# Row-wise exponentials with a later factor, redistributed weight transposes and spare matmuls in a dynamic-convolution network

### What is the reference?

```python
pf = relu(x @ W1.T + b1) @ W2.T + b2                  # B,H,W,32
mask = softmax((pf @ mask_token.T) over all pixels of an image)   # 8 masks
mwf = (mask.sum(0)[..., None] * pf).sum(axis=(1, 2))  # 32 numbers per image
conv_w = (mwf @ Wh.T + bh).reshape(B, 32, 32, 3, 3)   # filters of each image
xp = quick_gelu(x @ Wd.T + bd)
xc = conv3x3(xp, conv_w)                              # own filters per image
out = quick_gelu(xc) @ Wu.T + bu + x
```

### What does the change do?

In the convolution layers the exponentials take each row's own maximum. A second, small exponential of (row maximum - common maximum) gives a factor for each row, by which the row's sum and its share of the weight are multiplied. The transposes of `Wh` are issued in pieces of 3, 3, 3, 4 and 11 turns between the softmax steps, the first piece ahead of the transposed maximum. The hyper matmuls go before the fold of the next block's bias and signal each half; the filter transposes signal each half too. Between the two layers the fourth up product goes between the relu and the front matmuls of image 0's second half. In the drain of the last attention block TensorE issues four spare matmuls of 256 columns, whose result nothing reads.

```diff
...
                 attend(k, 2)
                 for s in range(SLOTS):
                     weigh(k, s)
+            if k == QUADS and from_image:
+                keep_warm(4, banks[2])
             if prev:
                 xn2_transposed(k - 1)
             if k == QUADS and to_image:
...
 
 
 SOFTMAX_PE = ("logits", "max_t", "top_back", "sum")
-SOFTMAX_DVE = ("row_max", "top", "top_wide", "minus_top", "inv_sum", "share")
+SOFTMAX_DVE = ("row_max", "top", "top_wide", "below_top", "part", "inv_sum", "share")
 
 
 def steps_to(steps, name, n):
...
 
     @block.tensor
     def _(pe):
+        def wait_for_half(n, b, h):
+            pe.wait_ge(up_added, ADDS * (n - 1) + UNITS * b + GROUP * (h + 1))
+
         def both(n, b, h):
-            if n > 0:
-                pe.wait_ge(up_added, ADDS * (n - 1) + UNITS * b + GROUP * (h + 1))
+            wait_for_half(n, b, h)
             features.relu_on_pe(pe, relu_ps, n, b, h)
             features.front_on_pe(pe, front_ps, n, b, h)
 
...
         def turn_max(n):
             pe.wait_ge(softmax_dve, steps_to(SOFTMAX_DVE, "row_max", n))
             pe.wait_ge(front_done, IMAGES * HALVES * (n + 1))
-            pe.transpose(max_t_ps, row_max[:, :], ident[:, :]).then_inc(softmax_pe, 1)
+            pe.transpose(max_t_ps, minus_row_max[:, :], ident[:, :]).then_inc(softmax_pe, 1)
 
         def spread_top(n):
             pe.wait_ge(softmax_dve, steps_to(SOFTMAX_DVE, "top_wide", n))
...
                       ).then_inc(softmax_pe, 1)
 
         def add_sums(n):
-            pe.wait_ge(exp_done, n + 1)
-            pe.matmul(sum_ps, weights.mask_sums[:, :], row_sum[:, :], start=True, stop=True).then_inc(softmax_pe, 1)
+            pe.wait_ge(softmax_dve, steps_to(SOFTMAX_DVE, "part", n))
+            pe.matmul(sum_ps, weights.mask_sums[:, :], part[:, :], start=True, stop=True).then_inc(softmax_pe, 1)
 
         def spread_weight(n):
             pe.wait_ge(softmax_dve, steps_to(SOFTMAX_DVE, "share", n))
...
                                  start=h == 0, stop=h == HALVES - 1)
             last.then_inc(features_done, 1)
 
-        def turn_hyper(n, j):
-            use = BANKS_OF_TURNS * n + j
-            if use == 0:
-                pe.wait_ge(weights.hyper_loaded, DMA * LAYERS)
-            if j > 1:
-                pe.wait_ge(wh_copied, use - 1)
-            for slot, i in enumerate(turns(j)):
+        def turn_hyper(n, first, end):
+            for i in range(first, end):
+                j, slot = divmod(i, TURNS_OF_BANK)
+                if n == i == 0:
+                    pe.wait_ge(weights.hyper_loaded, DMA * LAYERS)
+                if j > 1 and slot == 0:
+                    pe.wait_ge(wh_copied, BANKS_OF_TURNS * n + j - 1)
                 for c in range(GROUP):
                     last = pe.matmul(turned_ps[j % 2][group(c), slot * OUTPUTS:(slot + 1) * OUTPUTS],
                                      w_hyper[:, n, GROUP * i + c, 0:DOWN], ident[0:OUTPUTS, 0:OUTPUTS],
                                      start=True, stop=True)
-            last.then_inc(wh_turned, 1)
+                if i + 1 == turns(j).stop:
+                    last.then_inc(wh_turned, 1)
 
         def hyper(n):
             pe.wait_ge(mwf_done, n + 1)
...
                     outputs = wh_t[:, :, :].rearrange("p (j t) o -> p j t o", t=GROUP)[:, JS * i:JS * (i + 1), c, :]
                     last = pe.matmul(unit_ps[i][group(c), 0:JS * OUTPUTS].rearrange("p (j o) -> p j o", o=OUTPUTS),
                                      mwf[:, :], outputs, start=True, stop=True)
-            last.then_inc(hyper_done, 1)
+                last.then_inc(hyper_done, 1)
 
         def turn_filters(n):
             for i in range(HALVES):
...
                 for j in range(JS):
                     last = pe.transpose(unit_ps[HALVES + i][0:OUTPUTS, j * P:(j + 1) * P], hyper_t[:, i, j, :],
                                         ident[:, :])
-            last.then_inc(hyper_turned, 1)
+                last.then_inc(hyper_turned, 1)
 
         def convolve(n, b, g):
             use = use_of(n, b, g)
...
             last.then_inc(conv_done, 1)
 
         def layer(n):
+            turn_hyper(n, 0, 3)
             turn_max(n)
-            turn_hyper(n, 0)
+            turn_hyper(n, 3, 6)
             spread_top(n)
-            turn_hyper(n, 1)
+            turn_hyper(n, 6, 9)
             add_sums(n)
-            turn_hyper(n, 2)
+            turn_hyper(n, 9, 13)
             spread_weight(n)
-            turn_hyper(n, 3)
-            turn_hyper(n, 4)
+            turn_hyper(n, 13, TURNS)
             pool_features(n)
+            hyper(n)
             if n == 0:
                 last.fold_beta2(pe, relu_ps)
             else:
                 last.fold_beta1(pe, relu_ps)
-            hyper(n)
             turn_filters(n)
             first, second, third, fourth = order(n)
             convolve(n, *first)
...
                 up(pe, n, *third)
                 pe.wait_ge(last.folded, 2)
                 both(n + 1, 0, 0)
-                both(n + 1, 0, 1)
+                wait_for_half(n + 1, 0, 1)
+                features.relu_on_pe(pe, relu_ps, n + 1, 0, 1)
                 up(pe, n, *fourth)
+                features.front_on_pe(pe, front_ps, n + 1, 0, 1)
                 both(n + 1, 1, 0)
                 both(n + 1, 1, 1)
                 logits(n + 1)
...
             features.front_on_act(act, front_ps, n, b, h)
 
         def exp(n):
-            act.wait_ge(softmax_dve, steps_to(SOFTMAX_DVE, "minus_top", n))
-            act.activation(weight[:, :], logit_ps[:, 0:UNIT], ACT.Exp, bias=minus_top[:, :],
+            act.wait_ge(softmax_dve, steps_to(SOFTMAX_DVE, "row_max", n))
+            act.activation(weight[:, :], logit_ps[:, 0:UNIT], ACT.Exp, bias=minus_row_max[:, :],
                            accum_out=row_sum[:, :]).then_inc(exp_done, 1)
+
+        def factor_of_row(n):
+            act.wait_ge(softmax_dve, steps_to(SOFTMAX_DVE, "below_top", n))
+            act.activation(factor[:, :], below_top[:, :], ACT.Exp).then_inc(exp_done, 1)
 
         def copy_hyper(n, j):
             act.wait_ge(wh_turned, BANKS_OF_TURNS * n + j + 1)
             if n > 0:
-                act.wait_ge(hyper_done, n)
+                act.wait_ge(hyper_done, HALVES * n)
             these = turns(j)
             act.activation(wh_t[:, these.start:these.stop, :],
                            turned_ps[j % 2][:, 0:len(these) * OUTPUTS].rearrange("p (i o) -> p i o", o=OUTPUTS),
                            ACT.Copy).then_inc(wh_copied, 1)
 
         def copy_filters(n):
-            act.wait_ge(hyper_done, n + 1)
+            act.wait_ge(hyper_done, HALVES * (n + 1))
             act.activation(hyper_t[:, 1, :, :].rearrange("p j o -> p (j o)"), unit_ps[1][:, 0:JS * OUTPUTS], ACT.Copy
                            ).then_inc(hyper_copied[1], 1)
 
...
             for b, h in features.order(n)[IMAGES if n == 0 else 0:]:
                 both(n, b, h)
             exp(n)
-            for j in range(BANKS_OF_TURNS):
+            copy_hyper(n, 0)
+            factor_of_row(n)
+            for j in range(1, BANKS_OF_TURNS):
                 copy_hyper(n, j)
             copy_filters(n)
             for b, g in order(n):
...
         def statistics(n):
 
             dve.wait_ge(softmax_pe, steps_to(SOFTMAX_PE, "logits", n))
-            dve.tensor_reduce(row_max[:, :], logit_ps[:, 0:UNIT], AX.X, ALU.max).then_inc(softmax_dve, 1)
+            dve.tensor_reduce(minus_row_max[:, :], logit_ps[:, 0:UNIT], AX.X, ALU.max, negate=True
+                              ).then_inc(softmax_dve, 1)
             dve.wait_ge(softmax_pe, steps_to(SOFTMAX_PE, "max_t", n))
-            dve.tensor_reduce(top[...], max_t_ps.rearrange("p (b u m) -> p b m u", b=IMAGES, u=UNITS), AX.X, ALU.max,
-                              negate=True).then_inc(softmax_dve, 1)
+            dve.tensor_reduce(top[...], max_t_ps.rearrange("p (b u m) -> p b m u", b=IMAGES, u=UNITS), AX.X, ALU.min
+                              ).then_inc(softmax_dve, 1)
             dve.wait_ge(softmax_dve, steps_to(SOFTMAX_DVE, "top", n))
             dve.tensor_copy(top_wide[...], top[...].unsqueeze(2).to_broadcast([1, IMAGES, UNITS, MASKS])
                             ).then_inc(softmax_dve, 1)
             dve.wait_ge(softmax_pe, steps_to(SOFTMAX_PE, "top_back", n))
-            dve.tensor_copy(minus_top[:, :], top_ps).then_inc(softmax_dve, 1)
+            dve.tensor_tensor(below_top[:, :], top_ps, minus_row_max[:, :], ALU.subtract).then_inc(softmax_dve, 1)
+            dve.wait_ge(exp_done, 2 * (n + 1))
+            dve.tensor_tensor(part[:, :], row_sum[:, :], factor[:, :], ALU.mult).then_inc(softmax_dve, 1)
             dve.wait_ge(softmax_pe, steps_to(SOFTMAX_PE, "sum", n))
             dve.reciprocal(inv_sum[:, :], sum_ps).then_inc(softmax_dve, 1)
             dve.wait_ge(softmax_dve, steps_to(SOFTMAX_DVE, "inv_sum", n))
```

(12 more changed lines are left out.)

### What did one profiled run look like?

One profiled execution on the slowest core, in us unless ns is written; L12 is line 12 of the kernel. 1 busy time (PEld: TensorE's weight loads), 2 busy tenths in 40 slices (PEclk: granted clock), 3 DMA queues, 4 the chain that ended last, 5 costly groups with the idle time before them and its releaser, 6 DMA issues.

```text
span 483.3 us, 15674 instructions; the slowest of 8 cores (478.6 to 483.3 us)
## 1 busy us (share of the span) xinstructions
PE 451.7 (93%) x6451; PEld 316.0 (65%) x6451; DVE 353.3 (73%) x1252; ACT 313.1 (65%) x538; POOL 287.0 (59%) x413
## 2 busy tenths in 40 slices
PE   6789999999997999898988988999999999999986
PEld 4366677767675676544343466777777777777764
DVE  7878777897749877224543899888888888888851
ACT  1367777778775777463352366777777777778851
POOL 5558688755545642145094469777777777766320
PEclk9899999999999999899999999999999999999997
DMA  6414800000000000034061000000000000000000
GB/s 137 131 13 89 176 6 3 1 3 1 1 3 3 1 3 2 1 91 120 5 171 37 1 3 1 15 14 16 14 14 16 14 15 14 15 14 17 14 14 25
DMA packets 15322, 14.93 MB, mean 31 GB/s; under 512 B 10160, under 2 KB 14036, under 8 KB 14932
## 3 DMA queue, kind: packets, MB, share of 16 engines
q1 hardware_dynamic: 11884, 11.08, 9.2%
q0 software_dynamic: 1536, 2.50, 2.1%
q10 hardware_dynamic: 1832, 0.37, 0.5%
HBM read 6.38 MB, written 2.41 MB: 18 GB/s over the span
## 4 chain that ended last, share of the span: by engine, by line
PE 78%; DVE 11%; POOL 4%; issue 3%; ACT 1%; DMA 1%; ACTq 0%; POOLq 0%; DVEq 0%
PE bank L567 15%; PE bank L577 11%; PE bank L522 6%; PE bank L425 6%; PE bank L512 6%; PE bank L499 5%; PE bank L487 4%; PE bank L543 4%; PE bank L470 4%; PE bank L477 4%; PE bank L1585 3%; PE bank L534 2%; PE bank L1185 2%; POOL last_rstd L772 1%; PE bank L1415 1%
## 5 line engine op out<-in xcount | busy, mean ns | idle before, releaser
L780 POOL TENSOR_TENSOR first_prob<-first_prob,first_row_max 128x512 f32<-128x512 f32 (+1 forms) x39 | 38.7, 993 | 41.5 <-DVE first_row_max L934 41.2
L780 POOL TENSOR_TENSOR last_prob<-last_prob,last_row_max 128x392 f32<-128x392 f32 x48 | 40.7, 851 | 23.4 <-DVE last_row_max L934 23.4
L772 POOL TENSOR_TENSOR last_rstd<-last_moments,minus_half 98x8 f32<-98x8 f32 (+1 forms) x19 | 27.7, 1457 | 36.9 <-DVE last_moments L880 36.9
L567 PE MATMUL bank<-last_xn_t,last_w 128*128 128x392 f32 x96 | 43.1, 539 | 1.2 <-ACT last_xn_t L673 1.2
L772 POOL TENSOR_TENSOR first_rstd<-first_moments,minus_half 128x8 f32<-128x8 f32 (+2 forms) x17 | 22.2, 1308 | 34.9 <-DVE first_moments L880 34.9
L567 PE MATMUL bank<-first_xn_t,first_w 128*128 128x512 f32 (+1 forms) x78 | 40.3, 608 | 1.0 <-ACT first_xn_t L673 1.0
L803 POOL TENSOR_SCALAR last_xn<-last_x_all,last_moments,last_rstd 98x96 f32<-98x96 f32 x56 | 39.9, 722 | 1.5
L1686 POOL DMA_DIRECT2D conv_down<-conv_front x48 | 23.7, 503 | 27.0 <-ACT conv_front L1210 26.8
L577 PE MATMUL bank<-last_w,last_hid_t 128*98 128x96 f32 x384 | 37.4, 254 | 0.0
L577 PEld LDWEIGHTS bank<-last_w,last_hid_t 128*98 128x98 f32 x384 | 35.2, 169 | 2.2 <-issue 0.7
L724 ACT ACT_TABLE_LOAD x27 | 34.6, 1283 | 0.5
(11 more groups left out here) (225 smaller groups left out, 1177.4 us busy)
## 6 DMA issues: line engine op xcount, KB each, us to landing
conv_down<-conv_front SPq DMA_DIRECT2D x48, 50.8 KB, 2.5
conv_down<-conv_front POOLq DMA_DIRECT2D x48, 50.8 KB, 2.2
conv_w_hyper<-L_Wh SPq DMA_DIRECT2D x2, 1188.0 KB, 11.3
y<-last_y SPq DMA_DIRECT2D x16, 147.0 KB
first_x_all<-x SPq DMA_DIRECT2D x1, 1392.0 KB, 8.0
first_x_all<-x SPq DMA_DIRECT2D x1, 768.0 KB, 6.6
first_w<-L_w ACTq DMA_DIRECT2D x2, 144.0 KB
last_w<-L_w SPq DMA_DIRECT2D x2, 144.0 KB
```

The lines of the kernel that those rows point to most:

```text
L567: pe.matmul(by_token(h_bank[i], n), w1[:, i * P:(i + 1) * P], xn2_t[:, 0:n, :, :], start=True, stop=True).then_inc(h_done, 1)
L772: last = pool.tensor_tensor(rstd[:, norms, 0:n], moments[:, 5, norms, 0:n], minus_half[0:TOKENS, norms, 0:n], ALU.pow)
L780: pool.tensor_tensor(logits, logits, row_max[:, s, 0:2 * n].unsqueeze(2).to_broadcast([P, 2 * n, N]), ALU.subtract).then_inc(sub_done, 1)
```

### What were the times without the change?

| | |
|---|---|
| median of 3 runs | 485.27 us (484.13 to 486.10) |
| time of the profiled execution | 485.33 us |
| span of its slowest core (core 0) | 483.3 us |
| spans of the 8 cores | 478.6 to 483.3 us |
| mean granted TensorE clock of core 0 | 0.986 |
| PE busy | 451.7 us (93%) |
| DVE busy | 353.3 us (73%) |
| ACT busy | 313.1 us (65%) |
| POOL busy | 287.0 us (59%) |
| chain that ended last, by engine | PE 78%, DVE 11%, POOL 4%, issue 3% |

### Faster or slower?

The kernel now needs 1.2% less time.

| | before | after |
|---|---|---|
| median | 485.27 us | 479.35 us |
| profiled execution | 485.33 us | 479.35 us |
| span of its slowest core | 483.3 us (core 0) | 477.6 us (core 7) |
| spans of the 8 cores | 478.6 to 483.3 us | 474.6 to 477.6 us |
| PE busy | 451.7 us (93%) | 450.9 us (94%) |

The ratio is 0.9878 (95% interval 0.9860 to 0.9896): 5.92 us less. One execution of the changed kernel took 498.94 us and one of the last experiment 499.08 us, with two cores of one die at a granted clock of 0.93; the ratios leave both out.

What follows compares the result with a forecast made beforehand. TensorE was taken as the last wait in most of the changed stretch; convolution 3.0 us and drain 2.1 us sum to 5.1 us, from 485.27 to 480.2 us, between 478.2 and 483.2.

Steps and rivals of the forecast that it cites:

- The convolution, forecast 3.0 us: Convolution layers: 1.15 us less in each of two layers plus 0.7 us in the turn between them, 3.0 us.
- softmax and pooling: Each convolution layer: share matmul 0.75 us earlier, less what the pooling does not hide, counted as 0.65 us.
- hyper matmuls, fold and filters: Each layer: fold (0.71 us) behind the hyper matmuls covers filter copies, half the bias additions start earlier; 0.5 us estimated.
- the fourth up product: Turn between layers: it stood behind a front matmul, TensorE waited 0.83 us for its additions; moves up by 0.7 us.
- the eleven turns: TensorE behind the share matmul: eleven turns, 2.25 us, a little more than the pooling hides.
- the exponential that needs no common maximum: Layer 1 softmax: exponential ends near 248.24, so the share matmul starts near 250.25, 0.75 us earlier.
- the third bank waited for a copy behind the exponential: Layer 1 before: third bank of turned weights waits for ScalarE's first copy, holding the share matmul to 251.01.
- The drain, forecast 2.1 us: Last drain: spare matmuls keep full clock; transposes save 0.35, hidden matmuls 1.4, output matmuls 0.3: 2.1 us.
- the hidden matmuls: Drain: six matmuls take 4.29 us, 0.72 apart, at 1.2 GHz; full clock saves 1.4 us.
- The output matmuls: Drain: full clock saves 0.3 us on them.
- 1.1 us is too short for the clock to fall: Drain: spare matmuls leave about 1.1 of 2.35 us idle, assumed too short for the clock to fall; no row settles it.
- The way to end slower: Longer factor chain, convolution waiting for image 1's shifted rows, clock still falling: 486.5 us; slower by over 0.5% given 0.03.

Runs made afterwards that it cites:

- the last experiment: Changed kernel with the turns issued in whole banks again (5, 5, 5 and 9) in their old places, early exponentials kept: 480.67 us, ratio 0.9898 to before.

### Why was the prediction right?

The forecast was 480.2 us, and the kernel took 479.35 (485.27 before). The change made the kernel faster by two separate parts: about 3.3 us on every core from the convolution, and 2.1 to 2.6 us of the slowest core's time from the spare matmuls in the drain, which keep TensorE's granted clock at 1.00 (2.4 GHz). With the spare matmuls alone the kernel took 482.90 us against 485.51 on the same chip; with everything but them it took 481.69. Both terms were put too low, 5.1 us in sum, and the way to the softmax's gain was in part another.

**The convolution, forecast 3.0 us, was 3.27.** On TensorE, from the first logits to layer 1's first convolution, 45.38 us became 42.11. Forecast and measured for the parts: softmax and pooling 0.65 in each layer, 0.88 and 0.66 measured; hyper matmuls, fold and filters 0.5 in each, 0.50 and 0.58 measured; the fourth up product 0.7, 0.65 measured. No run made the fold's move, the half signals or the up product alone, but their stages were the same within 0.02 us in every kernel that had them. The softmax share of 0.65 contained a loss: the eleven turns (weight transposes) behind the share matmul, which spreads the weight of each row, were said to outlast the pooling by a little. They did not: the stage took 3.10 us with nine turns and with eleven.

**The reason given for the softmax was only in part right.** The forecast began from the exponential that needs no common maximum. Two runs with one half of the softmax change each showed that it is the order of the turns that pays most: with the turns dealt and the exponentials from the common maximum again, the way from logits to shares fell from 5.49 to 4.90 us in layer 0 and from 5.48 to 4.89 in layer 1; with the early exponentials and the old order it fell only to about 5.3 and 5.26. On top of dealt turns the early exponentials were worth 0.29 and 0.07 us, and the times, 479.69 us without them and 479.35 with them, are too near to each other to tell apart, the more so as they were not taken side by side. In layer 1 the early exponential starts behind its table load (244.77 to 246.05), and the factor and the product (0.20 and 0.16 us, and the ways between engines) stand before the sums. What had held the shares back were whole banks of five turns, 1.03 us each, in two places. Ahead of the matmul that spreads the common maximum, dealing brought the sums 0.26 us earlier. Between sums and shares it took out 0.33 us. The step that the forecast started from, that the third bank waited for a copy behind the exponential, was there, but worth only 0.16 us: with early exponentials and whole banks the way from sums to shares was 1.27 us and not 1.43.

**The drain, forecast 2.1 us, was mis-sized.** On a core that had lost the clock it gave 2.86 us (12.89 to 10.03). The term that was off is that of the hidden matmuls: a saving of 1.4 out of 4.29 us puts the six records at 0.48 us each at full clock. One record did last 0.51 us there, but they overlap: all six took 2.24 us, 0.37 each, so that 2.05 us came back. The output matmuls gave 0.5 and not 0.3, the transposes 0.35 as forecast. The four spare matmuls were said to leave 1.1 of the 2.35 us idle. They took 1.92 us (each appears as two records) and left 0.59. So the assumption that 1.1 us is too short for the clock to fall was never put to the test; that no core lost the clock is shown for 0.59 us.

**What the prediction left out** is that the clock fell on only some cores. Without spare matmuls it fell in this drain on 4 of 8 cores in one profiled execution and on 7 of 8 in another; with them on none of 32, in four kernels. The time is that of the slowest core, so that nearly the whole loss stands in it although half of the cores may be free of it. It can be a little less than the drain of one hit core gives, since another core is then the slowest: with each core's excess over a drain of 10.03 us taken off its span, the longest span in the profiled execution without spare matmuls but with the rest of the change falls from 479.5 us to an estimated 476.9, by 2.6 us where the slowest core's drain had lost 2.98.

**The way to end slower did not come about.** It had the second image's shifted rows hold up the convolution, which now starts earlier. They did not: the first 48 records of layer 1's convolution took 4.16 us in both kernels, and from its first matmul to the output matmuls at the start of the drain it was 208.76 us before and 208.72 after. The clock did not fall in the drain either, and the longer chain through the factor cost less than the early exponential gave.

### What carries over to other kernels?

Where one engine carries both a serial chain of small steps and a pool of filler work, size each piece of filler to the gap that it goes into; a piece issued ahead of a chain step costs what is left of it when the step is ready (0.33 and 0.52 us for pieces of 1.03 us here), and moving the step's inputs earlier gains little while that piece stands in front. Where several cores run without waiting for one another and the slowest is timed, look at every core for losses that strike at random: one that hit half of the cores cost nearly the full amount here, and filler work in the idle time ahead of the last stage took it away. Cost a run of pipelined matmuls by what the whole run takes in a row at the same clock, not by the duration of one record.

### What did the runs show of the hardware?

An idle time of 2.35 us on TensorE, followed by 0.54 us of transposes and 0.58 us of idle time, was sometimes enough for the granted clock to go from 1.00 to 0.50 (2.4 to 1.2 GHz) and sometimes not, in the same program and the same execution: 11 of 16 cores without the spare matmuls lost it. The loss began at different points: on some cores the transposes were slow already (0.89 us against 0.54), on others only the later hidden matmuls (3.21 and 3.56 us in all against 4.29 and 2.24). With 1.92 us of spare work and 0.59 us of idle time no core lost it. The Trainium skill says something of the same kind of a kernel's start on its page "TensorE: Matmul & The Clock Gate", section "Part 1: The HAM clock gate": what watches TensorE's activity runs on freely and does not start anew with the kernel, so that one kernel shows different numbers of slow matmuls from run to run. The traces agree in the scatter, with 4 cores of 8 in one execution and 7 in another; what it comes from, no run here shows.

A smaller dip of the same kind sits in the first block's drain, which the change did not touch. Its first hidden matmuls took 2.05 to 2.07 us in place of 1.12 on cores 0 and 7 of the kernel before, on core 2 of the kernel after and on two cores of the kernel with early exponentials and whole banks, 5 of 48 cores in all; on core 0 before, the granted clock was 0.50 from 196 to 198 us. Cores 0 and 7 of before are those with both losses, and they have the longest spans (483.3 and 483.1 us). Whether spare matmuls would help there as well was not tried.
